# Rounded weights through memory as bf16, token rows gathered per tile, in a fused adjacency and mixture-of-experts kernel

## The edit

All rounded matrices now go to device memory as bf16. Rounding writes one of three int16 buffers (w_out), a clip from int16 to bf16 follows on VectorE (for the last three matrices a Sign on ScalarE), and GpSimd issues the store. SyncE loads them back, expert by expert, into four slots in place of two. The token rows are stored once, in token order, with both chosen experts and both weights in the row. Which token stands in which place of which tile is worked out with one-hot matrices on VectorE and 32 matmuls; GpSimd gathers the rows of each tile by these indices, at first six tiles ahead, into four buffers. GpSimd has no arithmetic left, and its branches on ended experts are gone; the loops of most engines are written out. Hunks of mere declarations, and the switch of the layer norm's result to x_all in TensorE's and VectorE's code, are left out.

```diff
...
-    ROW = H // 2 + 3
-    SCALE, TOKEN, WEIGHT = H // 2, H // 2 + 1, H // 2 + 2
+    ROW = H // 2 + 5
+    SCALE, CHOSEN, WEIGHTS = H // 2, H // 2 + 1, H // 2 + 3
+    PAIRED = TT * TOPK
     MATS = 3
     WLEN = KH * I
     NW = E * MATS
     STAGES = 3
-    ARENA = 13360
+    ROWS_AHEAD = 4
+    EXPERTS_IN = 4
...
-    xs = nc.dram_tensor("routed_rows", [TILES * P, ROW], F32)
+    rows_dram = nc.dram_tensor("token_rows", [T + P, ROW], F32)
...
-        w8 = sb("w8", [P, NW, WLEN], I8)
-        arena_w = sb("arena_w", [P, 2 * MATS * WLEN], BF16)
+        arena_w = sb("arena_w", [P, EXPERTS_IN * MATS * WLEN], BF16)
+        w_out = [sb(f"w_out{s}", [P, WLEN], I16) for s in range(STAGES)]
+        w_junk = sb("w_junk", [P, WLEN], I8)
         arena = sb("arena", [P, ARENA], F32)
...
         hm = sb("hm", [P, 4, RT])
-        stage = [arena_w[:, 2 * s * WLEN:2 * (s + 1) * WLEN].bitcast(F32) for s in range(STAGES)]
+        stage_at = (EXPERTS_IN * MATS - 2 * STAGES) * WLEN
+        stage = [arena_w[:, stage_at + 2 * s * WLEN:stage_at + 2 * (s + 1) * WLEN].bitcast(F32) for s in range(STAGES)]
         slot_w = arena_w[:, :]
...
+        h_sb = x_all
+        assert 2 * TT * N <= stage_at
+        sim = arena_w[:, 0:2 * TT * N].bitcast(F32).rearrange("p (t n) -> p t n", t=TT)
         below = ctx_sb
...
                 load_weights(n)
             for n in range(STAGES + 1, NW):
-                if n == NW - 1:
-                    sp.wait_ge(s_fill, 1)
-                    for half in range(2):
-                        sp.dma_start(sums[T:T + P, half * (H // 2):(half + 1) * (H // 2)],
-                                     fill_rows[:, 0:H // 2]).then_inc(s_zeroed, 16)
-                    sp.dma_start(xs[:, :].rearrange("(t p) r -> p t r", p=P),
-                                 fill_rows[:, :].unsqueeze(1).to_broadcast([P, TILES, ROW])).then_inc(s_zeroed, 16)
                 load_weights(n)
-            for u in range(2):
-                sp.wait_ge(s_scattered[u], 16 * TT // 2)
-            sp.wait_ge(s_scattered2, 16 * TT)
-            def load_rows(i, par):
-                sp.dma_start(xr_f[par], xs[bass.ds(i * P, P), :]).then_inc(s_xr_in[par], 16)
-            load_rows(0, 0)
-            load_rows(1, 1)
-            with sp.Fori(0, (TILES - 3) // 2) as j:
-                for u in range(2):
-                    sp.wait_ge(s_xt, 2 * j + u + 1)
-                    sp.wait_ge(s_rows_read, 2 * j + u + 1)
-                    load_rows(2 * j + u + 2, u)
-            assert TILES % 2 == 1
-            sp.wait_ge(s_xt, TILES - 2)
-            sp.wait_ge(s_rows_read, TILES - 2)
-            load_rows(TILES - 1, 0)
+            def kept(k):
+                s, turn = place_of(k)
+                sp.wait_ge(s_kept[s], 16 * turn + 16)
+            def gate_up_in(e):
+                if e:
+                    sp.wait_ge(s_gate_up_in, 32 * e)
+                for m in range(2):
+                    k = e * MATS + m
+                    kept(k)
+                    o = ((e % EXPERTS_IN) * MATS + m) * WLEN
+                    sp.dma_start(slot_w[:, o:o + WLEN], w_dram[k, :, :]).then_inc(s_gate_up_in, 16)
+            def down_in(e):
+                if e:
+                    sp.wait_ge(s_down_in, 32 * e)
+                k = e * MATS + 2
+                kept(k)
+                for half in range(2):
+                    o = ((e % EXPERTS_IN) * MATS + 2) * WLEN + half * WLEN // 2
+                    sp.dma_start(slot_w[:, o:o + WLEN // 2],
+                                 w_dram[k, :, half * WLEN // 2:(half + 1) * WLEN // 2]).then_inc(s_down_in, 16)
+            sp.wait_ge(s_adj, TT)
+            for e in range(2):
+                gate_up_in(e)
+                down_in(e)
+            for s in range(STAGES):
+                sp.wait_ge(s_w8[s], LAST_TURN[s])
+            for e in range(2, EXPERTS_IN):
+                gate_up_in(e)
+                down_in(e)
+            sp.wait_ge(s_tables, 1)
+            for e in range(EXPERTS_IN, E):
+                end = sp.value_load(ends_i[0:1, 0, e - EXPERTS_IN:e - EXPERTS_IN + 1], min_val=1, max_val=TILES)
+                sp.wait_ge(s_gu, 2 * end)
+                sp.wait_ge(s_tables, 1)
+                gate_up_in(e)
+                sp.wait_ge(s_y, end + 1)
+                sp.wait_ge(s_tables, 1)
+                down_in(e)
             sp.wait_ge(s_added, 16 * TILES)
...
+            pool.wait_ge(s_masks, 10)
+            for half in range(2):
+                pool.dma_start(sums[T:T + P, half * (H // 2):(half + 1) * (H // 2)],
+                               fill_rows[:, 0:H // 2]).then_inc(s_zeroed, 16)
+            pool.dma_start(rows_dram[T:T + P, :], fill_rows[:, :]).then_inc(s_zeroed, 16)
+            def keep(k):
+                s, turn = place_of(k)
+                pool.wait_ge(s_clipped[s], turn + 1)
+                pool.dma_start(w_dram[k, :, :], w_out[s][:, :].bitcast(BF16)).then_inc(s_kept[s], 16)
+            for k in range(W_REST + 1):
+                keep(k)
...
-                    if c and t % HALF == 0:
...
-            pool.wait_ge(s_w8[2], LAST_TURN[2])
-            pool.wait_ge(s_clipped, 1)
-            expand_gate_up(1)
-            expand_down(1)
-            pool.wait_ge(s_tables, 1)
-            pool.wait_ge(s_x1_stored, 16 * B)
-            ends_of = [pool.value_load(ends_i[0:1, 0, e:e + 1], min_val=0, max_val=TILES) for e in range(E - 2)]
-            def when_ended(tile, expand_next):
-                for e in range(E - 2):
-                    with pool.If(ends_of[e] == tile):
-                        expand_next(e + 2)
-            def add(i, par):
-                if not (isinstance(i, int) and i == 0):
+            pool.wait_ge(s_rows_stored, 16 * B)
+            def gather(i):
+                if i >= ROWS_AHEAD:
+                    pool.wait_ge(s_xt, i - ROWS_AHEAD + 1)
+                    pool.wait_ge(s_rows_read, i - ROWS_AHEAD + 1)
+                pool.indirect_dma_start(
+                    xr_f[i % ROWS_AHEAD], None, rows_dram[:, :],
+                    bass.IndirectOffsetOnAxis(ap=tile_tokens[:, i:i + 1], axis=0)).then_inc(s_xr_in[i % ROWS_AHEAD], 16)
+            def add(i):
+                if i:
                     pool.wait_ge(s_added, 16 * i)
-                    pool.sem_inc(s_y_free, 1)
-                pool.wait_ge(s_tokens, i + 1)
                 pool.wait_ge(s_y_copied, 2 + i + 1)
-                pool.sem_inc(s_due, 1)
                 pool.indirect_dma_start(
-                    sums[:, :], bass.IndirectOffsetOnAxis(ap=tile_tokens[par][:, :], axis=0),
-                    y_sb[par], None, compute_op=ALU.add).then_inc(s_added, 16)
-                for ended in ((1, 2, 3) if isinstance(i, int) and i == 0 else (i + 3,)):
-                    when_ended(ended, expand_gate_up)
-                when_ended(i + 1, expand_down)
-            when_ended(0, expand_gate_up)
-            when_ended(0, expand_down)
-            add(0, 0)
-            with pool.Fori(0, (TILES - 1) // 2) as j:
-                for u in range(2):
-                    add(1 + 2 * j + u, 1 - u)
+                    sums[:, :], bass.IndirectOffsetOnAxis(ap=tile_tokens[:, i:i + 1], axis=0),
+                    y_sb[i % 2], None, compute_op=ALU.add).then_inc(s_added, 16)
+            SOONER = 6
+            for i in range(SOONER):
+                gather(i)
+            for k, _s in REST[1:]:
+                keep(k)
+            for b in range(B):
+                pool.wait_ge(s_x1_stored[b], 16)
+            for i in range(TILES):
+                if i + SOONER < TILES:
+                    gather(i + SOONER)
+                add(i)
...
                                         start=(t == 0), stop=(t == TT - 1))
             last.then_inc(s_rank, 1)
-            weight_sum(NW - 1, NW)
+            pe.wait_ge(s_wscale, 1 + W_REST + 1)
+            for n in range(1, len(REST)):
+                weight_sum(W_REST + n, W_REST + n + 1, col=n)
+            pe.wait_ge(s_hot, 1)
+            for n in range(PAIRED):
+                last = nc.tensor.matmul(bank[2][:, 0:2 * TILES], place_hot[:, n, :],
+                                        token_hot[:, n, :, :].rearrange("p w i -> p (w i)"),
+                                        start=(n == 0), stop=(n == PAIRED - 1))
+            last.then_inc(s_places, 1)
...
             def expert(i):
                 return pe.value_load(tab_i[0:1, bass.ds(i, 1)], min_val=0, max_val=E - 1)
-            def rows_T(i, par):
...
-            def rounded(k, s):
+            def rounded(k, s, turn):
+                if turn:
+                    act.wait_ge(s_kept[s], 16 * turn)
                 act.wait_ge(s_wscale, 1 + k + 1)
                 act.wait_ge(s_gamma, 1)
-                nc.scalar.activation(w8[:, bass.ds(k, 1), :], stage[s], ACT.Copy,
+                nc.scalar.activation(w_out[s][:, :], stage[s], ACT.Copy,
                                      scale=wscale[:, bass.ds(k, 1)]).then_inc(s_w8[s], 1)
...
```

(150 more changed lines are left out.)

305 lines of the change are left out of this document (114 added, 191 removed).

## The computation

```python
# adjacency, added to x
Q, K = ctx @ Wq.T, ctx @ Wk.T                      # ctx: (4, 512, 128)
sim = Q K^T / (sqrt(32) * 4)                       # (4, 512, 512)
A = sigmoid(sim) * (sim >= the 153rd largest of its row)
x = x + (1 - g) * layernorm(x) + g * (A + A^T) / 2
# experts, added to x
h = layernorm(x).reshape(2048, 512)
probs = softmax(h @ router_w.T)                    # 8 experts, best 2, renormalised
weight_quant(w)     = clip(round(w * s), -1, 1) / s,      s = 1 / mean|w|
activation_quant(v) = clip(round(v * s), -128, 127) / s,  s = 127 / max|v| of the row
y_e = bitlinear(up * relu(gate)**2, down_w[e])     # gate, up: 512 -> 1024, down: 1024 -> 512
x = x + sum over the 2 chosen experts of combine * y_e
```

## Baseline

| quantity | value |
|---|---|
| time, median of 3 runs | 630.53 us (630.05 to 631.37) |
| profiled execution: time, span | 632.56 us, 630.8 us |
| busy over the span: PE, DVE, ACT, POOL | 361.7, 458.8, 372.0, 184.9 us |
| stretch 50 to 150 us: DVE busy, DMA share | 94.58 us of 100, 0.69 |
| stretch 150 to 250 us: DVE busy, DMA share | 78.09 us of 100, 0.61 |
| stretch 300 to 350 us: PE busy, POOL busy | 0.59 and 40.80 us of 50 |
| stretch 400 to 500 us: PE busy | 96.24 us of 100 |
| bytes moved | 110.57 MB, mean 175 GB/s |

### Profiler output for the unedited kernel

One profiled execution on the slowest core, in us unless ns is written; L12 is line 12 of the kernel. 1 busy time (PEld: TensorE's weight loads), 2 busy tenths in 40 slices (PEclk: granted clock), 3 DMA queues, 4 the chain that ended last, 5 costly groups with the idle time before them and its releaser, 6 DMA issues.

```text
span 630.8 us, 9618 instructions
## 1 busy us (share of the span) xinstructions
PE 361.7 (57%) x1950; PEld 193.1 (31%) x1950; DVE 458.8 (73%) x1044; ACT 372.0 (59%) x480; POOL 184.9 (29%) x127
## 2 busy tenths in 40 slices
PE   6900000000854773685000089999998997999970
PEld 2300000000522432463000034455444543455530
DVE  1889999998497895567627058888886885688850
ACT  2665676653368657647222057787776874778740
POOL 1005446422021120000788513232323242422221
PEclk9965555555867966887555589999999998999986
DMA  6937768752556659800921252757587566664332
GB/s 205 403 135 277 266 255 314 271 213 64 203 201 216 244 205 319 227 0 0 376 85 59 101 225 44 222 109 218 110 247 217 134 179 140 186 141 62 57 52 33
DMA packets 30382, 110.57 MB, mean 175 GB/s; under 512 B 3088, under 2 KB 13584, under 8 KB 24208
## 3 DMA queue, kind: packets, MB, share of 16 engines
q1 hardware_dynamic: 17632, 66.33, 30.0%
q0 software_dynamic: 10608, 39.64, 24.1%
q10 hardware_dynamic: 2112, 4.19, 1.8%
HBM read 60.89 MB, written 24.10 MB: 135 GB/s over the span
## 4 chain that ended last, share of the span: by engine, by line
DMA 29%; DVE 24%; PE 21%; issue 12%; POOL 7%; ACT 3%; DVEq 1%; POOLq 1%; SPq 0%; ACTq 0%
DMA out<-arena,tile_tokens 25%; DVE arena L982 7%; POOL routed_rows L450 7%; PE bank L635 4%; PE bank L574 3%; DVE w L931 2%; DVE low L970 2%; PE bank L520 2%; PE bank L539 2%; PE bank L655 2%; PE bank L546 2%; PE bank L548 2%; DVE m L1053 2%; DVE arena L1049 2%; DMA arena_w<-w 1%
## 5 line engine op out<-in xcount | busy, mean ns | idle before, releaser
L635 PE MATMUL bank<-arena_w,arena 128*128 x624 | 145.0, 387 | 8.8 <-DMA arena_w<-w 7.1
L478 POOL DMA_INDIRECT out<-arena,tile_tokens x39 | 63.9, 1638 | 183.0 <-issue 108.6
L698 ACT ACTIVATE arena<-arena_w 128x4096 int8<-128x4096 f32 x23 | 83.1, 3612 | 48.1 <-DMA arena_w<-gateT_in 22.0
L416 POOL TENSOR_SCALAR w<-w 128x4096 int8<-128x4096 int8 x16 | 58.4, 3651 | 168.1 <-ACT w L704 146.2
L635 PEld LDWEIGHTS bank<-arena_w,arena 128*128 128x128 bf16 x624 | 60.6, 99 | 77.4 <-issue 15.6
L1237 DVE TENSOR_TENSOR arena<-bank,arena 128x512 f32<-128x512 f32 x78 | 53.6, 687 | 41.7 <-ACT arena L818 41.6
L814 ACT ACTIVATE arena<-bank 128x512 f32<-128x512 f32 x78 | 46.7, 599 | 49.9 <-PE bank L635 49.9
L505 PE MATMUL bank<-abs_part,ones_f 128*128 (+1 forms) x48 | 11.5, 309 | 112.4 <-ACT arena L698 64.0
L655 PE MATMUL bank<-arena_w,arena 128*128 x312 | 74.9, 384 | 0.4 <-issue 0.4
L704 ACT ACTIVATE w<-arena_w,wscale 128x4096 f32 (+1 forms) x12 | 44.3, 3703 | 26.9 <-DVE wscale L925 24.5
L982 DVE TENSOR_SCALAR_CACHE_REDUCE arena<-w,now 128x512 f32<-128x512 f32 x80 | 54.2, 739 | 0.2
(11 more groups left out here) (191 smaller groups left out, 627.0 us busy)
## 6 DMA issues: line engine op xcount, KB each, us to landing
arena_w<-w POOLq DMA_DIRECT2D x24, 1024.0 KB, 6.8
arena_w<-gateT_in SPq DMA_DIRECT2D x8, 2048.0 KB, 7.7
arena_w<-upT_in SPq DMA_DIRECT2D x8, 2048.0 KB, 7.8
arena_w<-downT_in SPq DMA_DIRECT2D x8, 2048.0 KB, 7.8
routed_rows<-fill_rows SPq DMA_DIRECT2D x1, 5050.5 KB, 28.0
arena<-routed_rows SPq DMA_DIRECT2D x39, 129.5 KB, 2.5
arena<-x_in SPq DMA_DIRECT2D x4, 1024.0 KB, 7.0
out<-arena ACTq DMA_DIRECT2D x4, 1024.0 KB, 4.4
```

The source lines that it names most:

```text
L416: order.note(pool.tensor_scalar(w8[:, k, :], w8[:, k, :], 1.0, -1.0, ALU.min, ALU.max))
L478: pool.indirect_dma_start(sums[:, :], bass.IndirectOffsetOnAxis(ap=tile_tokens[par][:, :], axis=0), y_sb[par], None, compute_op=ALU.add).t ...
L635: last = nc.tensor.matmul(bank[2 * hf + m][:, :], xT[par][:, k, :], slot_w[:, bass.ds(at + (m * WLEN + k * I + hf * 512), 512)], start=(k ...
L698: nc.scalar.activation(into, stage[s], ACT.Abs, accum_out=abs_part[:, bass.ds(k, 1)]).then_inc(s_abs, 1)
```

## Measured

Run time went down by 7.8%.

The changed kernel takes 582.06 us (median of 4 runs, 579.64 to 585.44) against 630.95 us (4 runs): ratio 0.9223, 95% interval 0.9189 to 0.9257. It is 48.9 us faster. The profiled execution took 579.64 us and has a span of 577.9 us, against 630.8 us before. That is the shortest of the four executions after the change, and the profiled one before (632.56 us) is above its median, so the spans differ by 52.9 us, 4 us more than the medians.

The account below looks back on a forecast made before the run. The expert loop was taken as nearly TensorE-bound (96.24 us of 100 busy), so the gain had to come from when it starts. Sum: 630.5 - 40 - 15 + 12 - 2 = 585.5 us; predicted 585 us, range 562 to 610.

Parts of the forecast that it names:

- the routing: From GpSimd's first scatter to the first transposes, 58.4 us were to become about 18 us: gain 40 us.
- the last term: In the stretch before the first transposes, the indices and one gather were to take 5 us.
- the stages ahead of it: Before the routing, clips moved to VectorE, cheaper copies and slower loads were to give a net loss of 12 us.
- the price of GpSimd's arithmetic to VectorE: While counting, L970 took 3.5 us four times, held up by GpSimd's arithmetic; 13 us were to come back.
- The slower loads that the forecast named: Ahead of the routing, added weight traffic was to slow the loads somewhat; no separate size given.
- The 48 MB of added traffic: Weight traffic the change was to add, slowing the loads somewhat ahead of the routing.
- the first tiles: From first transposes to steady gate and up, 39.5 us before, early loading of two experts was to gain 15 us.
- the 16 us for the pipeline: Between the first transposes and steady gate and up, the pipeline was to need some 16 us.
- the loop: In the expert loop, nearly TensorE-bound, removing GpSimd's branches was to gain 2 us.
- the front: The stages ahead of the routing, where a net loss of 12 us was expected.
- The rival: Additions wait for gathers in GpSimd's queue: 1.5 to 2 us more for 38 tiles, about 650 us; chance of slower 0.03.
- a front loss of 40 us: The rival's assumed loss ahead of the routing, part of its sum of about 650 us.

## Review

### Why the prediction was right, and where it was wrong

**The outcome and its cause.** The kernel fell from 630.95 to 582.06 us. The main cause is that the routing no longer scatters rows. Before, GpSimd issued 32 indirect transfers one after another, and 58.95 us passed from the moment the places of the tokens were known to the first transposes of token rows; after, one-hot matrices, 32 small matmuls and one gather take 19.43 us. That is 39.5 us of the 52.9 us between the two profiled executions. With half of the scatters left out of the old kernel this stretch was 31.7 us and the time fell by 16.9 us.

Part of the 58.95 us was not the scatters' own. VectorE clipped eight int8 matrices in this stretch, and six of the 32 scatters, those beside the clips, took 2.7 to 4.5 us in place of 0.97; GpSimd's timeline and then VectorE's:

```profile
333.55 0.97 POOL L450 DMA_INDIRECT routed_rows<-arena,slots  x1 [0.30 <-issue]
334.83 4.53 POOL L450 DMA_INDIRECT routed_rows<-arena,slots  x1 [0.30 <-issue]
339.66 4.35 POOL L450 DMA_INDIRECT routed_rows<-arena,slots  x1 [0.30 <-issue]
```

```profile
334.64 9.26 DVE L1026 TENSOR_SCALAR w<-w 128x4096 int8<-128x4096 int8 x4
```

The six took 19.8 us, some 14 us more than six undisturbed ones. The change took these clips out of the stretch as well; how much of the 39.5 us the old scatters would have given back with the clips alone moved away was not tried.

**Right: the routing.** The forecast was 58.4 us replaced by 18 us, a gain of 40 us. It priced VectorE's one-hot work at 10 us (8.7 us came), the matmuls at 3 us (2.3 us) and the indices with one gather at 5 us. From the end of the one-hot work to the first transposes, matmuls included, 10.8 us passed (304.35 to 315.11 us), so the last term was some 3.5 us too small, and the first two being too large hid part of it. The sum held since nothing else was due in that stretch.

**Wrong: the stages ahead of it were to lose 12 us and gained 7.2 us.** The step that failed is the price of GpSimd's arithmetic to VectorE: it was counted as 13 us and was about 29.

- A clip from int16 to bf16 takes VectorE 1.22 us; the forecast allowed up to 2.7 us and put the sum of twenty at 25 to 50 us. It came to 24.5 us, the low end, which is also what a net loss of 12 us after 13 us given back amounts to.
- GpSimd's arithmetic had cost more than the 13 us counted. The old kernel's timelines, GpSimd and then VectorE, show the wait itself:

```profile
84.44 3.60 POOL L416 TENSOR_SCALAR w<-w 128x4096 int8<-128x4096 int8 x1 [3.25 <-DVE w L931]
```

```profile
84.55 3.53 DVE L970 COPY_PREDICATED low<-side,now 128x32 f32<-128x32 int32 x1
```

  VectorE's copy of 32 elements a row starts 0.1 us after GpSimd's clip and ends with it, at 88.08 and 88.04 us. The same copy takes 0.2 us in the new kernel. While counting, the copies were held up by 13.3 us in all, and eight roundings took 22.2 us in place of 18.8. The batches were left out of the forecast's count. There VectorE makes sixteen passes over the adjacency with a SCALAR_TENSOR_TENSOR (ns of the shortest, the median and the longest):

```profile
L1067 DVE SCALAR_TENSOR_TENSOR arena<-w,thr,arena x16: 737/743/4083, 158.4 to 230.7; 128x512 f32<-128x512 f32 x16
```

  Three of them, each beside one of GpSimd's clips, took about 4 us. The sixteen took 21.0 us, against 11.0 us in the new kernel; another 2.3 us went the same way in the first batch. That is 16.7 us while counting and 12.3 us in the batches, 29 us against the 24.5 us that the clips now take. With the clips given back to GpSimd the new kernel took 599.46 us, 17.4 us more; while counting, VectorE's roundings rose from 2.35 to 3.45 us, and in the batches the sixteen passes from 11.0 to 20.8 us. The Trainium skill, "SBUF — State Buffer", section "SBUF: two separate sides", says of the port pair that these two engines share that it is "an exclusive lock, not a bandwidth split"; this trace agrees, with 3.53 us for a copy that takes 0.2 us alone.
- The move of two weight magnitudes on ScalarE from before the norm to behind the router was overlooked. Before, they and a wait for their weights filled the 9.2 us from the end of the last adjacency batch (239.74 us) to the first normalised row (248.90 us):

```profile
240.27 3.62 ACT L698 ACTIVATE arena<-arena_w 128x4096 int8<-128x4096 f32 x1 [0.56 <-ACT arena L735]
...
245.29 3.62 ACT L698 ACTIVATE arena<-arena_w 128x4096 int8<-128x4096 f32 x1 [1.31 <-DMA arena_w<-upT_in]
```

  After, one rounding stands there and the stretch is 5.4 us. It was paid back in part: VectorE waits for the scales of the three late matrices before it makes its one-hot matrices, and router to places takes 2.2 us more.

  These sizes, with the wait below, add up to a gain of about 3 us; where the other 4 of the 7.2 us come from was not traced.

The slower loads that the forecast named are real (2 MB take 9.2 to 11.6 us in place of 7.7 to 7.8 us), but VectorE sets the pace of counting, and it waited only 3.3 us for a store. The 48 MB of added traffic in the forecast count the stores and loads of the new kernel alone; the old one's int8-to-bf16 transfers went away, and the bytes moved rose from 110.57 to 128.70 MB.

**Wrong: the first tiles were to gain 15 us and lost 7.9 us.** The forecast read the 8.60 us transfer of weights at the end of the chain as a wait of TensorE, and took 401.3 us for the start of the steady loop. TensorE's timeline of the old kernel shows that it was steady already and waited 0.20 us for those weights (and 0.54 us for rows):

```profile
394.31 3.62 PE L635 MATMUL bank<-arena_w,arena 128*128 x16
397.78 0.62 PE L645 MATMUL bank<-ident_b,arena 128*128 128x128 bf16 x8
398.24 1.89 PE L655 MATMUL bank<-arena_w,arena 128*128 x8
400.67 0.40 PE L620 MATMUL bank<-ident_b,arena 128*128 128x128 bf16 x4 [0.54 <-DMA arena<-routed_rows]
```

  The fifth tile's gate and up started 26.7 us after the first transposes, with no wait for weights to lose. On the forecast's own mark, the seventh tile's gate and up, 39.5 us before became 46.3 us and not 24: the 16 us for the pipeline were too few, since even without the Sign passes the fifth tile starts only after 28.6 us. What the change added is real: three Sign passes of 3.6 us each. With them moved to VectorE the same stretch was 28.6 us in place of 34.6 us, but the kernel took 581.57 us, as before that edit. The 6 us were given back, in the loop for the most part, since additions became the pace there: in the median they land 5.0 us after issue, beside an expert's loads up to 9.6 us. With the loads of the last four experts left out as well, no addition took over 5.4 us and the time was 577.07 us. The Trainium skill, "DMA: Bandwidth & Descriptors", section "Issuing engines are not separate DMA queues", says that transfers of all issuing engines run on the same 16 DMA engines and interleave; this agrees with those landings.

**Wrong: the loop was to gain 2 us and gained 14.1 us.** The forecast took the old loop for almost free of waits, from a TensorE share of 96% in the stretch from 400 to 500 us. In that stretch and behind it TensorE waited for weights twice:

```profile
474.88 3.62 PE L635 MATMUL bank<-arena_w,arena 128*128 x16 [3.02 <-DMA arena_w<-w]
...
532.84 6.15 PE L635 MATMUL bank<-arena_w,arena 128*128 x16 [3.90 <-DMA arena_w<-w]
```

  From the fifth tile to the last matmul it took 226.8 us before and 215.7 us after, 11.1 us less; the two waits, and the 2.5 us by which the matmuls behind the second one were slower, are about 9.5 us. The other 3.0 of the 14.1 us lie behind the last matmul, where the last addition is issued 4.4 us later in place of 6.5. In the old kernel GpSimd issued each slot transfer behind an addition, and the additions lagged: first to last they stood 6.25 us apart in the mean, and a tile of TensorE takes 5.86 us. With the slot transfers cut to a thirty-second the old kernel's TensorE took 217.2 us, and the kernel was 7.4 us faster; additions still 6.09 us apart then set its end. In the changed kernel they stand 5.92 us apart, and 5.2 to 5.3 us where they follow back to back. With two slots in place of four the changed kernel's TensorE met no wait for weights in the loop, so the number of slots did not make the old waits. The loads there (1 and 0.5 MB) landed in 6.2 us in the median, the old slot transfers (1 MB) in 6.8 us, so what is left is mainly when the old ones were issued, behind the additions. That is argued: the old kernel with its transfers issued from another engine was not tried. Nor was it tried what the branches on GpSimd and its wait for ScalarE's copy of each tile's tokens cost.

**The sum.** 585 us was close to 582.06 us because errors cancelled: the front came out 19 us better than forecast, the first tiles 23 us worse and the loop 12 us better. That is luck. Only the routing term is evidence for the reading behind it. The rival, additions held up by gathers in GpSimd's queue, did not come about: the median landing of an addition is 5.1 us after the change, against 5.0 us, and additions stand 5.92 us apart in place of 6.25. Nor does its sum come out: 1.5 to 2 us more for each of 38 tiles and a front loss of 40 us give 670 us or more. 650 us needs the growth to count from the 5.0 us of a landing, with 5.9 us of TensorE a tile in any case.

### What to carry to other kernels

Look for serial issue on one engine in a stretch where the others are idle: there each step counts nearly in full, and a gain can be forecast from the rows. Leave room for what comes due next: the forecast of 40 us for the routing came out, but half of the scatters left out gave 16.9 us where 22 were expected. The length of a transfer in the chain of waits is not the wait that it caused; read the idle time of the engine that received it, and look at the whole loop: a wait of 3 us hid behind a share of 96%, and one of 3.9 us lay outside the stretch that was read. Before moving light arithmetic to a busy VectorE to spare GpSimd, count what GpSimd's arithmetic already costs VectorE in every stage, and after freeing one engine ask which serial chain behind it sets the pace next.

### What the runs showed of the hardware

- Arithmetic on GpSimd blocks some VectorE instructions for its whole length: a conditional copy of 128x32 took 3.53 us in place of 0.2, a rounding of 128x4096 from float32 to int16 3.45 us in the mean in place of 2.35, and a SCALAR_TENSOR_TENSOR of 128x512 up to 4.08 us in place of 0.74.
- It goes the other way too: an indirect transfer of 128 rows that GpSimd issued held it for 0.97 us alone and for up to 4.53 us beside VectorE's int8 clips.
- An indirect addition of 128 rows lands in 5.0 us in the median and in up to 9.7 us beside SyncE's loads of an expert's weights. With GpSimd's own transfers of weights, in the old kernel, the longest took 6.7 us.
- After the 3.9 us in which TensorE waited for weights, its next 16 matmuls took 6.15 us in place of 3.62 us; after the earlier wait of 3.02 us they took 3.62 us, with a granted clock of 1.00 from 475 to 481 us. The table by stretch of the old kernel gives the granted clock in the third column from the end:

```profile
528.00:533.00 5.00, 1.10 (x9) 0.56 (x7) 4.00 (x8) 1.99 (x4) 1.96 (x1) 0.81 0.85 277
533.00:539.00 6.00, 6.00 (x20) 2.32 (x20) 0.88 (x3) 1.23 (x2) 1.83 (x3) 0.59 0.36 46
```

  The clock was 0.59 of full speed in the mean over those 6 us, that is mostly the lower level of 1.2 GHz, so that a wait of 3.9 us cost about 6.4 us (3.9 + 6.15 - 3.62).
